# Combine weights spread over the partitions by transfers inside SBUF instead of by products

## The edit

The product with the selection matrix, the matrix itself and the low part of combT go. In their place one SBUF tile, spread, holds for each of the 11 groups the combine weights of a chunk, 128 x 512. The transfer queue fills group g with one or two transfers (18 for the 11 groups): each reads one row of combT, 512 floats of one partition, as many times as there are rows to fill. A group is filled again for the next chunk once the step that read it is done. VectorE's second multiplication reads this tile in SBUF instead of PSUM. On TensorE and ScalarE steps 0 and 1 come before the last two of the first chunk's router stages; GpSimd splits the first two weight groups there.

```diff
-        combT = sb("combT", [P, 2, CH], f32r)
-        pick = sb("pick", [P, E * I], f32r)
+        combT = sb("combT", [P, 2, CH], f32)
+        spread = sb("spread", [P, G, CH], f32)
...
+        def experts_of(g):
+
+            cuts = sorted({g * P, (g + 1) * P} | {e * I for e in range(E) if g * P < e * I < (g + 1) * P})
+            return [(a // I, a - g * P, b - g * P) for a, b in zip(cuts, cuts[1:])]
...
@@ SyncE (issues the transfers)
-            for t in range(0, TT, 2):
-                sp.wait_ge(sm["out_ready"], t + 2)
-                sp.dma_start(ov[:, t:t + 2, :], x1[:, t:t + 2, :]).then_inc(sm["out_stored"], 16)
+            def spread_comb(c):
+
+                sp.wait_ge(sm["combT_done"], c + 1)
+                for g in range(G):
+                    wait(sp, "hid_done", G * (c - 1) + g + 1)
+                    for e, a, b in experts_of(g):
+                        sp.dma_start(spread[a:b, g, :], combT[e:e + 1, c % 2, :].unsqueeze(1).to_broadcast([1, b - a, CH]))\
+                            .then_inc(spread_loaded[g], 16)
+
+            spread_comb(0)
+            for c in range(NCH):
+                if c + 1 < NCH:
+                    spread_comb(c + 1)
+                for t in range(TPC * c, TPC * (c + 1), 2):
+                    sp.wait_ge(sm["out_ready"], t + 2)
+                    sp.dma_start(ov[:, t:t + 2, :], x1[:, t:t + 2, :]).then_inc(sm["out_stored"], 16)
@@ GpSimd
-            pre_all(pool, pre)
-            prepare_pick()
+            pre_first(pool, pre)
             split_lo(0)
             split_lo(1)
+            pre_last(pool, pre)
@@ TensorE
-            def expand_comb(n):
-                c, g = n // G, n % G
...
-                nc.tensor.matmul(ps_comb, pick[:, g * P:(g + 1) * P], combT[:, c % 2, :], start=True, stop=True)\
-                    .then_inc(sm["comb_x"], 1)
...
-            pre_all(pe, pre)
+            pre_first(pe, pre)
+            gate_up(0)
+            gate_up(1)
+            pre_last(pe, pre)
             for n in range(STEPS + LAG):
-                if n < STEPS:
+                if 2 <= n < STEPS:
                     gate_up(n)
-                    expand_comb(n)
@@ ScalarE
-            pre_all(act, pre, split_hi)
+            pre_first(act, pre, split_hi)
+            gates(0)
+            gates(1)
+            pre_last(act, pre)
@@ VectorE
-                dve.wait_ge(sm["comb_x"], n + 1)
-                V.tensor_tensor(hid[:, n % 2, :], hid[:, n % 2, :], ps_comb, ALU.mult).then_inc(sm["hid_done"], 1)
+                c, g = n // G, n % G
+                dve.wait_ge(spread_loaded[g], 16 * len(experts_of(g)) * (c + 1))
+                V.tensor_tensor(hid[:, n % 2, :], hid[:, n % 2, :], spread[:, g, :], ALU.mult)\
+                    .then_inc(sm["hid_done"], 1)
```

More of the change, by code:

```diff
@@ L45, in sandwich_layer @@
     HRING = 3
-    EP = 32
     PIECES = E // 2
@@ L153, in sandwich_layer @@
         ps_a = ctx.enter_context(nc.psum_tensor("ps_a", [P, 2, CH], f32))
-        ps_comb = ps_s[:, 2, 0:CH]
         ps_pre = ps_s[:, 2, CH:2 * CH]
@@ L165, in sandwich_layer @@
             vb_hi_done vb_lo_done vb_ready vb_done vb_added
-            wr_loaded wr_hi_done wr_lo_done before_set pick_set pick_cut pick_hi_done pick_done combT_zero before_done
+            wr_loaded wr_hi_done wr_lo_done before_set before_done
             stat1 aggr1 eps1 std1 rstd1 z_norm x1_done stat2 aggr2 eps2 std2 rstd2 xn2_done xn2_t xT2_hi xT2_lo
             logits_ready lmax_done lsub_done ex_done gt_done ge_done ties_done beats_done rank_done sel_done
-            wsum_done winv_done comb_ready comb_t combT_hi combT_lo
-            gu_hi_done gu_lo_done d_hi_done d_lo_done gate_ready up_ready comb_x silu_done mul_done hid_done
+            wsum_done winv_done comb_ready comb_t combT_done
+            gu_hi_done gu_lo_done d_hi_done d_lo_done gate_ready up_ready silu_done mul_done hid_done
             h_hi_done h_lo_done down_done y_copied stat3 aggr3 eps3 std3_done rstd3_done yn_done out_ready
@@ L182, in sandwich_layer @@
         d_loaded = sem("d_loaded")
+        spread_loaded = [sem(f"spread_loaded{g}") for g in range(G)]
         block = ctx.enter_context(nc.Block())
@@ L239, in sandwich_layer, with pre_first @@
         WARM = 40
-        def pre_all(eng, pre, split=None):
-            for s in range(G):
+        def pre_first(eng, pre, split=None):
+            for s in range(G - 2):
                 pre(0, s)
@@ L246, in pre_all, with pre_last @@
                     split(s // 4)
+        def pre_last(eng, pre):
+            for s in range(G - 2, G):
+                pre(0, s)
         def hooks(n, pre, post):
@@ L432, in _ @@
             pool.wait_ge(sm["acc_done"], HALVES)
[L434 to L445, removed]
             def split_lo(g):
@@ L681, in pre @@
                         pe.wait_ge(sm["xn2_done"], TPC * (c + 1))
-                        wait(pe, "combT_lo", c)
+                        wait(pe, "combT_done", c)
                     else:
@@ L935, in pre @@
                 if PRE_AT[s] == "turn_comb":
-                    if c == 0:
-                        act.wait_ge(sm["combT_zero"], 1)
                     act.wait_ge(sm["comb_t"], c + 1)
-                    nc.scalar.activation(combT[0:E, c % 2, :], ps_pre[0:E, :], ACT.Copy).then_inc(sm["combT_hi"], 1)
+                    nc.scalar.activation(combT[0:E, c % 2, :], ps_pre[0:E, :], ACT.Copy).then_inc(sm["combT_done"], 1)
             def post(c, s):
@@ L1269, in pre @@
                                     ALU.mult).then_inc(sm["comb_ready"], 1)
[L1270 to L1273, removed]
             def post(c, s):
@@ L1308, in hidden @@
                 dve.wait_ge(sm["mul_done"], n + 1)
-                dve.wait_ge(sm["comb_x"], n + 1)
-                V.tensor_tensor(hid[:, n % 2, :], hid[:, n % 2, :], ps_comb, ALU.mult).then_inc(sm["hid_done"], 1)
-            pre_all(dve, pre)
-            dve.wait_ge(sm["pick_hi_done"], 1)
-            V.tensor_copy(pick[EP:2 * EP, :], pick[0:EP, :]).then_inc(sm["pick_done"], 1)
+                c, g = n // G, n % G
+                dve.wait_ge(spread_loaded[g], 16 * len(experts_of(g)) * (c + 1))
+                V.tensor_tensor(hid[:, n % 2, :], hid[:, n % 2, :], spread[:, g, :], ALU.mult)\
+                    .then_inc(sm["hid_done"], 1)
+            pre_first(dve, pre)
+            pre_last(dve, pre)
             for n in range(STEPS + LAG):
```

## What the kernel has to compute

```python
router_logits = jnp.einsum('bsh,he->bse', x, Wr)
probs = jax.nn.softmax(router_logits.astype(jnp.float32), axis=-1)
topk_w, topk_idx = jax.lax.top_k(probs, K)                       # K = 2
topk_w = topk_w / jnp.sum(topk_w, axis=-1, keepdims=True)
combine = jnp.einsum('bsk,bske->bse', topk_w, jax.nn.one_hot(topk_idx, E))
g = jnp.einsum('bsh,ehi->besi', x, Wg)
u = jnp.einsum('bsh,ehi->besi', x, Wu)
h = jax.nn.silu(g) * u
y = jnp.einsum('besi,eih->besh', h, Wd)
out = jnp.einsum('bse,besh->bsh', combine, y)
```

## Where the time went without the edit

| | before |
|---|---|
| median of 3 runs | 2121.91 us (2121.78 to 2122.18) |
| the profiled execution: time, span | 2123.74 us, 2122.0 us |
| TensorE matmul busy | 2055.5 us (97%) |
| VectorE busy | 1729.2 us (81%) |
| GpSimd busy | 1548.7 us (73%) |
| ScalarE busy | 1411.4 us (67%) |
| DMA moved | 298.50 MB, mean 141 GB/s |
| mean granted TensorE clock | 0.985 |

### Its profile

One profiled execution on the slowest core, in us unless ns is written; L12 is line 12 of the kernel. 1 busy time (PEld: TensorE's weight loads), 2 busy tenths in 40 slices (PEclk: granted clock), 3 DMA queues, 4 the chain that ended last, 5 costly groups with the idle time before them and its releaser, 6 DMA issues.

```text
span 2122.0 us, 36773 instructions
## 1 busy us (share of the span) xinstructions
PE 2055.5 (97%) x13268; PEld 1871.5 (88%) x13268; DVE 1729.2 (81%) x2519; ACT 1411.4 (67%) x2575; POOL 1548.7 (73%) x1329
## 2 busy tenths in 40 slices
PE   6999999999999999999999999999999999849998
PEld 5899999989999999999999999899989999848887
DVE  7889878887989888988898888878888889865553
ACT  5777666776777767776777677767776777624333
POOL 2779777886878777876797788877797778845333
PEclk9999999999999999999999999999999999969999
DMA  4667667766667666765777576766676667720000
GB/s 105 156 156 179 154 143 163 165 162 160 147 159 174 153 147 157 176 159 136 164 174 164 132 164 161 178 146 153 154 174 142 148 147 166 193 72 1 11 11 21
DMA packets 216598, 298.50 MB, mean 141 GB/s; under 512 B 44896, under 2 KB 85344, under 8 KB 216416
## 3 DMA queue, kind: packets, MB, share of 16 engines
q1 hardware_dynamic: 216416, 296.15, 59.5%
HBM read 25.46 MB, written 2.10 MB: 13 GB/s over the span
## 4 chain that ended last, share of the span: by engine, by line
PE 85%; DVE 4%; SPq 4%; POOL 3%; ACT 2%; DMA 1%; issue 1%; POOLq 0%; DVEq 0%; ACTq 0%
PE ps_s L497 15%; PE ps_s L498 15%; PE ps_s L499 14%; PE ps_a L499 13%; PE ps_a L498 13%; PE ps_a L497 13%; SPq L316 3%; POOL pT_lo L409 3%; ACT probs L815 1%; PE ps_a L745 1%; PE ps_a L748 1%; PE ps_a L747 1%; DVE part_max L1061 1%; DMA pT<-probs 1%; PE ps_s L731 0%
## 5 line engine op out<-in xcount | busy, mean ns | idle before, releaser
L409 POOL TENSOR_TENSOR pT_lo<-pT,pT_hi 128x512 fp32r<-128x512 f32 x1024 | 1302.8, 1302 | 361.0 <-ACT pT_hi L828 359.7
L828 ACT ACTIVATE pT_hi<-pT 128x512 fp32r<-128x512 f32 x1024 | 613.0, 628 | 226.6 <-DMA pT<-probs 157.6
L815 ACT ACTIVATE probs<-ps_s,shift 128x1024 f32<-128x1024 f32 x512 | 566.6, 1109 | 226.0 <-DVE shift L1070 225.9
L1061 DVE TENSOR_REDUCE part_max<-ps_s 128x1 f32<-128x1024 f32 x512 | 622.0, 1217 | 68.5 <-PE ps_s L499 67.0
L1080 DVE STREAM_TRANSPOSE probs<-probs 128x1024 f32<-128x1024 f32 x512 | 619.4, 1229 | 64.7 <-ACT probs L815 63.7
L497 PE MATMUL ps_a<-pT_hi,v_hi 128*128 128x256 f32 x2048 | 578.8, 283 | 1.7 <-POOL pT_lo L409 1.6
L499 PE MATMUL ps_a<-pT_hi,v_lo 128*128 128x256 f32 x2048 | 580.0, 283 | 0.0
L498 PE MATMUL ps_a<-pT_lo,v_hi 128*128 128x256 f32 x2048 | 579.8, 283 | 0.0
L497 PE MATMUL ps_s<-kT_hi,qT_hi 128*128 128x512 f32 x1024 | 405.0, 395 | 11.7 <-ACT probs L815 8.6
L497 PEld LDWEIGHTS ps_a<-pT_hi,v_hi 128*128 128x128 f32 x2048 | 392.0, 191 | 19.7 <-POOL pT_lo L409 2.9
L498 PEld LDWEIGHTS ps_a<-pT_lo,v_hi 128*128 128x128 f32 x2048 | 392.0, 191 | 15.5
(11 more groups left out here) (161 smaller groups left out, 2935.8 us busy)
## 6 DMA issues: line engine op xcount, KB each, us to landing
pT<-probs SPq DMA_DIRECT2D x2048, 128.0 KB, 2.5
pT<-in_L_attn_x SPq DMA_DIRECT2D x4, 512.0 KB, 5.5
codes<-in_L_attn_wk_codes SPq DMA_DIRECT2D x16, 128.0 KB, 2.4
scales<-in_L_attn_wk_scales SPq DMA_DIRECT2D x64, 32.0 KB, 3.0
codes<-in_L_attn_wo_codes SPq DMA_DIRECT2D x16, 128.0 KB, 2.3
scales<-in_L_attn_wo_scales SPq DMA_DIRECT2D x64, 32.0 KB, 1.8
x<-in_L_attn_x SPq DMA_DIRECT2D x4, 512.0 KB, 7.5
layer_out<-x SPq DMA_DIRECT2D x8, 256.0 KB, 2.1
```

The costliest lines, as they stand in the source:

```text
L409: pool.tensor_tensor(pT_lo[:, p, :].rearrange("p (i n) -> p i n", i=Q4), pT[:, s % 2, g, :, t:t + 2, :].rearrange("p i t q -> p i (t q)"), ...
L815: nc.scalar.activation(out, src, ACT.Exp, bias=shift[:, s % SLOTS, r:r + 1], scale=SCALE, accum_out=sums[:, s % SLOTS, r, g:g + 1])\
L828: nc.scalar.activation(pT_hi[:, p, :].rearrange("p (i n) -> p i n", i=Q4), pT[:, s % 2, g, :, t:t + 2, :].rearrange("p i t q -> p i (t q)" ...
L1061: V.tensor_reduce(part_max[:, s % SLOTS, r, g:g + 1], ring_of("s", w, NG2 * r + g), AX.X, ALU.max)\
```

## On the chip

The edit cost 10.0% of the run time.

The changed kernel takes 2335.4 us (median of 4 runs, 2334.82 to 2336.37) against 2121.85 us before: a ratio of 1.0999, 95% interval 1.0986 to 1.1013. The profiled execution's span is 2333.1 us, 211.1 us longer than before.

What follows compares the result with a forecast made beforehand. The prediction took the transfers reading one SBUF row to bound the expert part, with TensorE mostly waiting: start 1897 us, plus 44 x 10.1 = 444 us, plus a 14 us tail, gives 2355 us, range 2305 to 2400.

Steps and rivals of the forecast that it cites:

- side sum: Whole kernel if the transfers hide: 10 us from TensorE's products plus about 4 us, 2122 - 14 = 2108 us.
- What bounds the kernel there: Expert part from 1896 us: TensorE bounds before, 4.8 us a step; after the change it mostly waits for transfers.
- The rate of one row: Expert-part transfers: one row gets an eighth of 202 to 208 GB/s, at best 26 GB/s, 10.1 us a step.
- the plateau: Attention part's transfers between SBUF tiles, reading 32 partitions each, hold 202 to 208 GB/s; taken for the read paths' limit.
- the sharing: SBUF reads: partitions assumed to share read paths in groups of four, so one row gets an eighth, at best 26 GB/s.
- Start and tail: Expert part: transfers serve the steps from about 1897 us; the last step still has its 14 us tail.
- the work moved ahead: Before 1896 us: two gate and up steps moved in, with GpSimd's freed setup work, may give about 4 us.
- 0.23 us per product: Expert part on TensorE: the next matmul starts 0.23 us after each removed product; 44 of them leave 10 us.
- The way to a faster kernel: Expert-part transfers: repeated one-row reads run at the plateau's rate, 1.3 us a step, and hide; 2108 us, faster 0.25.

## Afterwards

### Why the prediction was right in its time, and where its side sum failed

**The main cause.** The change makes every step wait for 262 KB that are read again and again from one partition, and such a source gives 27.5 GB/s on average: 9.54 us a step where TensorE needed 4.8 us. 44 steps at that pace, counted back from the last, begin near 1898 us and end at 2318 us, and the last norm and store add 15 us: 2333 us of the profiled span. With 16 copies of each row, eight partitions apart, and the same transfers, bytes, destinations and waits, the kernel took 2115.4 us. So it was the place of the source that made it slower, not the use of transfers.

**What bounds the kernel there.** The prediction read TensorE as the bound of the expert part before the change, and expected it to wait for the transfers after it. So it is: the transfers set the pace, VectorE waits 318.1 us for them in 44 waits, and TensorE is busy for only 254 of the 412 us from 1906 to 2318 us.

**The rate of one row.** The prediction gave one row an eighth of the plateau of 202 to 208 GB/s, on the assumption that four neighbouring partitions share a read path: 26 GB/s, 10.1 us a step. The runs bear the sharing out. With four copies of each row on neighbouring partitions the transfers gave 23 to 29 GB/s at first and the kernel took 2235.6 us; with four copies eight partitions apart they gave 94 to 105 GB/s and it took 2116.0 us.

The size was a little off: 9.54 us a step were measured, 27.5 GB/s. That is 24.6 us less over 44 steps. The start, the tail and some 2 us outside the profiled span go the other way, by about 5 us together, and this leaves the 20 us between the predicted 2355 and the measured 2335 us. Some 10 of the 24.6 us come from an overlap that the prediction left out. The first chunk's steps are 9.71 to 9.85 us apart, about 26.8 GB/s, except for two: 9.04 and 7.82 us, where the queue passes from partition 3 to 4 and from 7 back to 0 and two paths can be read at once. This overlap, and with it that a group ends after partition 3, is read from the trace; no run isolated it.

The Trainium skill (SBUF — State Buffer, "Door 1: The DMA port swizzle") puts partitions 0 to 3 on one port and measures 27.6 GB/s there; the trace agrees, with 27.5 GB/s on average from single rows of partitions 0 to 7, one row at a time. The page also puts partitions 32 apart on the same port, by which 16 copies eight partitions apart reach eight ports. The 180 to 210 GB/s that most slices show with 16 copies agree with it (eight times 27.5 GB/s would be 220, an estimate), though no run here took that rule by itself.

**Start and tail.** The prediction let the 44 steps begin at 1897 us and end 14 us before the span does. Counted back at 9.54 us a step they begin at 1898 us, and 15 us follow the last one.

**The side sum of what TensorE saves, which failed.** The prediction put the kernel at 2108 us if the transfers hid: 10 us for the 44 products that TensorE no longer makes, 4 us for the work moved ahead. With 16 copies of each row the transfers do hide, and the kernel took 2115.4 us, 7.8 us less than before instead of 14. VectorE's multiplications in that kernel (start us, us; L1310 is the first of a step, L1315 the second) show which part is missing:

```profile
1894.15 0.69 DVE L1310 TENSOR_TENSOR hid<-silu_g,ps_s 128x512 f32<-128x512 f32 x1 [0.27 <-PE ps_s L513]
1901.27 0.69 DVE L1315 TENSOR_TENSOR hid<-hid,spread 128x512 f32<-128x512 f32 x1 [6.42 <-DMA spread<-combT]
...
1951.79 0.69 DVE L1310 TENSOR_TENSOR hid<-silu_g,ps_s 128x512 f32<-128x512 f32 x1 [2.63 <-PE ps_s L513]
...
1956.01 0.69 DVE L1310 TENSOR_TENSOR hid<-silu_g,ps_s 128x512 f32<-128x512 f32 x1 [2.31 <-ACT silu_g L961]
1956.73 0.87 DVE L1315 TENSOR_TENSOR hid<-hid,spread 128x512 f32<-128x512 f32 x1
...
1960.23 0.69 DVE L1310 TENSOR_TENSOR hid<-silu_g,ps_s 128x512 f32<-128x512 f32 x1 [1.75 <-PE ps_s L513]
```

The three starts of the first multiplication from 1951.79 to 1960.23 us are 4.22 us apart; in the kernel before, the same three were 4.45 us apart (1951.28, 1955.73, 1960.19 us). The 0.23 us per product are therefore real. But step 11, the second chunk's first, starts at 1951.79 us here and at 1951.28 us before:

```profile
1951.28 0.69 DVE L1306 TENSOR_TENSOR hid<-silu_g,ps_s 128x512 f32<-128x512 f32 x1 [3.04 <-PE ps_s L499]
```

The first chunk gave back all that the earlier start (1894.15 against 1900.50 us) and its own eleven products had won. The two traces show three losses; no run took one of them by itself. First, the transfer that step 0 needs lands only for 1901.27 us, when the product with the selection matrix had delivered too (1901.22 us): step 1 starts 1.3 us earlier than before, where step 0 had started 6.35 us earlier.

Second, GpSimd sets the pace: from 1902.4 to 1916.8 us the chain that ended last runs over it alone. Its timeline (start us, us; no idle time in brackets means none) begins so:

```profile
1903.12 1.74 POOL L492 TENSOR_TENSOR h_lo<-hid,h_hi 128x512 fp32r<-128x512 f32 x1
1904.82 1.35 POOL L465 TENSOR_TENSOR gu_lo<-gu_raw,gu_hi 128x512 fp32r<-128x512 f32 x1
1906.12 0.74 POOL L470 TENSOR_TENSOR d_lo<-d_raw,d_hi 128x256 fp32r<-128x256 f32 x1
1906.82 1.19 POOL L480 TENSOR_TENSOR x<-x,acc 128x256 f32<-128x256 f32 x1
1907.97 1.35 POOL L492 TENSOR_TENSOR h_lo<-hid,h_hi 128x512 fp32r<-128x512 f32 x1
```

In the first chunk it still splits two weight tiles per step beside the hidden tile and the residual. From 1902.4 to 1920 us it runs without a gap, 4.3 to 4.9 us a step, so that a TensorE that needs 4.22 us gains nothing there. Before the change it ran as dense from 1902.5 to 1918 us, but at 4.0 us a step. In each of the first four steps one of its operations is about 0.45 us longer now, each time one that begins while VectorE multiplies two SBUF tiles. Two of these multiplications with 16 copies, and then the same two GpSimd operations (L492 and L480 above) in the kernel before:

```profile
1902.91 0.80 DVE L1315 TENSOR_TENSOR hid<-hid,spread 128x512 f32<-128x512 f32 x1
1906.21 1.20 DVE L1315 TENSOR_TENSOR hid<-hid,spread 128x512 f32<-128x512 f32 x1
...
1903.25 1.30 POOL L478 TENSOR_TENSOR h_lo<-hid,h_hi 128x512 fp32r<-128x512 f32 x1
1906.51 0.74 POOL L466 TENSOR_TENSOR x<-x,acc 128x256 f32<-128x256 f32 x1
```

At step 7 the kernel is only 0.56 us ahead of the one before. Third, TensorE's granted clock was 0.58 from 1934 to 1938 us, where it was 1.00 before the change: there matmuls of 512 columns start 0.43 us apart instead of 0.23 us, and step 8 starts 0.68 us later than before. This is the stretch with 16 copies, columns as in the table of the kernel before; there TensorE was busy 42.93 of 43.50 us at a clock of 1.00:

```profile
1906.50:1950.00 43.50, 41.51 (x236) 35.47 (x235) 26.02 (x44) 21.26 (x37) 30.82 (x27) 0.96 0.22 50
```

Why the clock fell there stays open; the kernel before has such a fall in its second chunk (0.70 from 1986 to 1990 us). From step 11 to the last one the kernel with 16 copies gains 8.6 us, close to the 33 x 0.23 = 7.6 us of the products. So the step of the side sum that failed is the first chunk, which it counted as about 6.5 us of gain and which gave none: it looked at TensorE's busy share in that stretch, and neither at the wait for the first transfer nor at GpSimd right behind TensorE, whose steps grew with the change.

**The way to a faster kernel** was that repeated reads of one row run at the rate of the plateau, 202 to 208 GB/s. They do not, with 27.5 GB/s; copies of the row spread over other paths come close, with 180 to 210 GB/s in most slices.

### What to carry to other kernels

A transfer inside SBUF is priced by the partitions that its source touches, not by its bytes alone: for each step, divide the bytes by the rate of the paths that are reached and compare that with the pace of the engine that waits. A row that is to be spread over 128 partitions wants copies on distant partitions first; a transposition that is being made anyway can put them there at little cost (VectorE's normalization, which writes 16 copies, took 0.69 us instead of 0.20 us for the first chunk). And before work is taken from the busiest engine, look which engine is next and what the change does to it: in the first chunk it was GpSimd, its step grew from 4.0 to between 4.3 and 4.9 us, and nothing was gained there.

### What the runs showed that was not expected

The busy share of the DMA engines says nothing of their bytes: from 1898 to 1912 us the 16 engines were 0.88 busy for a mean of 26 GB/s with one row as the source, and 0.83 busy for 185 GB/s with 16 copies. Some four engines (two tenths of the sixteen) moved 98 GB/s from four rows eight partitions apart, about 24 GB/s each. That is about twice the 12.8 GB/s each that sixteen engines showed in the attention part (205 GB/s in all).

VectorE's multiplication of two 128x512 tiles was held up only with its second operand in SBUF. With it in PSUM it took 0.686 to 0.689 us in all 44 steps before; from SBUF it took 0.691 us at best, 0.865 us in the median and up to 1.68 us in the kernel with 16 copies, where GpSimd is often at work beside it, and GpSimd's 1.3 us operation took up to 1.74 us there. In the changed kernel, with GpSimd mostly idle, the same multiplication took 0.692 us in the median. With 16 copies, each of GpSimd's four long operations of 1902 to 1917 us begins while such a multiplication runs, and is 0.44 to 0.46 us longer than before. That the two engines hold one another up is read from these rows; no run took it by itself.
